# A gated recurrence computed chunk by chunk with carried states, with its inputs, transposes and gate rows kept on chip

### Which function is being tuned?

```python
gate_input = jnp.concatenate([q, k, v], axis=-1)   # q = layernorm(x), k = v = ctx
igate = gate_input @ ig_kernel + ig_bias
fgate = gate_input @ fg_kernel + fg_bias
...
log_fg = jax.nn.log_sigmoid(fg)
cums = jnp.concatenate([jnp.zeros((B, NH, 1), log_fg.dtype), jnp.cumsum(log_fg, axis=-1)], axis=-1)
fg_mat = cums[..., :, None] - cums[..., None, :]
...
log_D = fg_mat + ig[..., None, :]
max_log_D = jnp.max(log_D, axis=-1, keepdims=True)
D = jnp.exp(log_D - max_log_D)
qk = jnp.einsum('bnsd,bntd->bnst', qh, kh) / jnp.sqrt(jnp.float32(DH))
C = qk * D
normalizer = jnp.maximum(jnp.abs(C.sum(-1, keepdims=True)), jnp.exp(-max_log_D))
h = jnp.einsum('bnst,bntd->bnsd', C / (normalizer + EPS_BACKEND), vh)
...
hn = (h - mean) * jax.lax.rsqrt(var + NORM_EPS) * outnorm_weight
...
x = x + jnp.tanh(g_xattn[0]) * hn
x = x + jnp.tanh(g_ffn[0]) * _L0_ffn_ref(...)          # eight routed experts
x = x + jnp.tanh(g_xattn[1]) * _L1_xattn_ref(...)      # scores = tril(ctx @ ctx.T) @ q
x = x + jnp.tanh(g_ffn[1]) * _L1_ffn_ref(...)          # two local-attention layers
```

### Which lines change?

Normalize: all sixteen loads are issued at once, the transposes and the context stay in SBUF, the gates are made as rows (64 output rows, 512 columns; each batch's weights stand in a zeroed window, so that all batches add up in one PSUM bank), and GpSimd writes the values with each head's mean taken away, so that the mean of the output need not be subtracted later. Scan: it reads the gate rows where they lie, and adds the factors that carry a state from one 128-token chunk to the next. Mlstm: sixteen steps of one batch and two heads. Each head has four diagonal 128 x 128 blocks only; what lies below them comes from a 64 x 65 state for each chunk (keys scaled on GpSimd, the recurrence on VectorE). The head's normalization is folded into one factor: sums of squares on ScalarE, the output weight and the addition to x on GpSimd. The loops of this phase and of retrieval are unrolled, and retrieval reads the context transposes from SBUF.

```diff
+        X = [R.sb(f"x{b}", [NT, D]) for b in range(B)]
+        XN = [R.sb(f"xn{i}", [NT, D]) for i in range(3)]
+        C, VE, XT, CT = K.ctok, K.vc, K.xnT, K.ctxT
...
+        Wz = R.sb("gate_weights", [B, 2 * KD, 2, BH])
...
+        gates = banks[B - 1]
...
+                for b in range(B):
+                    sp.dma_start(C[:, b], cb[b]).then_inc(c_in[b], 16)
+                    sp.dma_start(X[b][:], xb[b]).then_inc(x_in[b], 16)
...
+                    for i in range(NT):
+                        nc.gpsimd.tensor_tensor(VE[:, b, i, :, 0:DH], C[:, b, i, :].rearrange("p (h d) -> p h d", h=H),
+                                                vmean[b][:, i, :].unsqueeze(2).broadcast_to([P, H, DH]), ALU.add).then_inc(centred, 1)
...
+                def gate(b):
+
+                    for k in range(2 * KD):
+                        name, T = ("xT", XT) if k < KD else ("cT", CT)
+                        pe.wait_ge(*ring.moved(0, (name, b, k % KD)))
+                        mm = nc.tensor.matmul(gates[0:2 * BH, :], Wz[:, b, k].rearrange("p g r -> p (g r)"), T[:, b, k % KD, :],
+                                              start=False, stop=(b == B - 1 and k == 2 * KD - 1))
+                    return mm
...
+                for b in range(B + 1):
+                    if b < B:
+                        pe.wait_ge(c_in[b], 16)
+                        turned("cT", b, C[:, b])
+                    if b == 1:
+                        pe.wait_ge(ones_set, 1)
+                        pe.wait_ge(b_in, 32)
+                        nc.tensor.matmul(gates[0:2 * BH, :], bias[:].rearrange("p g b h -> p (g b h)"), ones[:], start=True, stop=False)
+                        pe.wait_ge(wg, 2 * B)
+                    if b >= 2:
+                        gate(b - 2)
+                    if b >= 1:
+                        pe.wait_ge(*normed.at(0, NT * b))
+                        turned("xT", b - 1, XN[(b - 1) % 3])
+                gate(B - 1).then_inc(gated, 1)
...
+                last = blocks(m)[:, 0:NT - 1, P - 1:P].broadcast_to([BH, NT - 1, P])
+                nc.vector.tensor_tensor(we[:], last, blocks(m)[:, 1:NT, :], ALU.subtract).then_inc(steps_ready, 1)
+                nc.vector.tensor_tensor(Fm[:], F[:], m[:], ALU.add).then_inc(summed, 1)
...
+                sp.wait_ge(carried, 1)
+                sp.dma_start(K.w_d[:, :], w[:].rearrange("p t n -> p (t n)")).then_inc(kept, 16)
+                sp.wait_ge(kept, 32)
...
+    STEPS = [(b, g) for b in range(B) for g in range(H // 2)]
+    N_STEPS, LAG = len(STEPS), 1
+    W, C_ = DH + 1, NT - 1
...
+                def rows(b):
+
+                    if b >= 2:
+                        sp.wait_ge(decay, 4 * (b - 1))
+                    for g in range(H // 2):
+                        sp.dma_start(MB[b % 2][:, 2 * g:2 * g + 2, :], mb[b, 2 * g * S:(2 * g + 2) * S].partition_broadcast(P)).then_inc(m_in[b % 2][g], 16)
+                    if b >= 2:
+                        sp.wait_ge(stated, 2 * (b - 1))
+                        sp.wait_ge(carried, 2 * (b - 1))
+                    for a in range(2):
+                        sp.dma_start(WB[b % 2][a * DH:(a + 1) * DH], cwb[b, a].partition_broadcast(DH)).then_inc(w_in[b % 2], 16)
...
+                    for a in range(2):
+                        if n >= 2:
+                            act.wait_ge(*ring.moved(0, ("qk", n - 2, a)))
...
+                def sums(n):
...
+                        if b >= 1:
+                            act.wait_ge(vared, b)
+                    for a in range(2):
+                        act.wait_ge(*ring.ready(0, ("pv", n, a)))
+                        bank = ring.bank(("pv", n, a))[:, 0:NT * W].rearrange("p (t w) -> p t w", t=NT)
+                        nc.scalar.activation(SQ[:, 2 * g + a], bank[:, :, 0:DH], ACT.Square).then_inc(squared, 1)
+                        nc.scalar.activation(NS[b % 3][:, 2 * g + a], bank, ACT.Copy).then_inc(*ring.out(("pv", n, a)))
...
+                def keys(b):
+
+                    nc.gpsimd.tensor_tensor(K.ctok[:, b, 0:C_].rearrange("p t (h d) -> p t h d", h=H), K.ctok[:, b, 0:C_].rearrange("p t (h d) -> p t h d", h=H),
+                                            K.ucol[:, :, b, :].unsqueeze(3).broadcast_to([P, C_, H, DH]), ALU.mult).then_inc(keyed, 1)
...
+                def mask(n):
+
+                    pool.wait_ge(decay, 2 * n + 2)
+                    diag = DT[n % 2][:].rearrange("p a (t n) -> p (a t) n", n=P)
+                    nc.gpsimd.affine_select(out=diag, in_=diag, compare_op=ALU.is_ge, fill=0.0, base=0,
+                                            pattern=[[0, 2 * NT], [1, P]], channel_multiplier=-1).then_inc(masked, 1)
...
+                def weigh(b):
...
+                    nc.gpsimd.tensor_tensor(hh, hh, wt[:].rearrange("p (h d) -> p h d", h=H).unsqueeze(2).broadcast_to([P, H, NT, DH]), ALU.mult).then_inc(weighed, 1)
...
+                def add(b):
...
+                    old = X[b % 3][:].rearrange("p t (h d) -> p h t d", h=H)
+                    nc.gpsimd.tensor_tensor(old, old, NS[b % 3][:, :, :, 0:DH], ALU.add).then_inc(x1, 1)
...
+                def power(b):
+
+                    pool.wait_ge(vared, b + 1)
+                    nc.gpsimd.tensor_tensor(rstd[:], var[:], K.half[:, 0:H * NT].rearrange("p (h t) -> p h t", h=H), ALU.pow).then_inc(powed, 1)
...
+                def queries(n):
...
+                    nc.vector.scalar_tensor_tensor(out=QW[n % 2][:], in0=K.xnT[:, b, g, P:S], scalar=float(DH) ** -0.5,
+                                                   in1=WB[b % 2][:, g, :], op0=ALU.mult, op1=ALU.mult).then_inc(carried, 1)
...
+                def scores(n):
+
+                    v.wait_ge(masked, n + 1)
+                    for a in range(2):
+                        name = ("qk", n, a)
+                        v.wait_ge(*ring.ready(0, name))
+                        nc.vector.scalar_tensor_tensor(out=CM[n % 2][:, a, :], in0=ring.bank(name)[:], scalar=float(DH) ** -0.5,
+                                                       in1=DT[n % 2][:, a, :], op0=ALU.mult, op1=ALU.mult).then_inc(*ring.out(name))
...
+                def states(n):
...
+                    then(nc.vector.tensor_copy(CS[n % 2][:, 0, :], bank[:, 0, :]))
+                    then(nc.vector.scalar_tensor_tensor(out=CS[n % 2][:, 1, :], in0=CS[n % 2][:, 0, :], scalar=WB[b % 2][:, g, P - 1:P],
+                                                        in1=bank[:, 1, :], op0=ALU.mult, op1=ALU.add))
+                    ins = nc.vector.scalar_tensor_tensor(out=CS[n % 2][:, 2, :], in0=CS[n % 2][:, 1, :], scalar=WB[b % 2][:, g, 2 * P - 1:2 * P],
+                                                         in1=bank[:, 2, :], op0=ALU.mult, op1=ALU.add)
...
+                def floors(b):
...
+                    then(nc.vector.scalar_tensor_tensor(out=den[:], in0=n, scalar=-1.0, in1=n, op0=ALU.mult, op1=ALU.max))
+                    then(nc.vector.scalar_tensor_tensor(out=q[:], in0=den[:], scalar=1.0e-6, in1=K.nlcol[:, :, b, :].rearrange("p t h -> p h t"),
+                                                        op0=ALU.add, op1=ALU.max))
+                    then(nc.vector.reciprocal(r[:], q[:]))
+                    nc.vector.scalar_tensor_tensor(out=rr[:], in0=r[:], scalar=1.0 / DH, in1=r[:], op0=ALU.mult, op1=ALU.mult).then_inc(*step.up())
+                    v.wait_ge(squared, 4 * (b + 1))
+                    nc.vector.tensor_reduce(ss[:], SQ[:], AX, ALU.add).then_inc(*step.up())
...
+                def scale(b):
...
+                    nc.vector.tensor_tensor(hh, hh, gain[:].unsqueeze(3).broadcast_to([P, H, NT, DH]), ALU.mult).then_inc(scaled, 1)
...
+                queries(0)
+                for n in range(N_STEPS + 3):
+                    if n < N_STEPS:
+                        scores(n)
+                        states(n)
+                    if n + 1 < N_STEPS:
+                        queries(n + 1)
+                    b = n // 2
+                    if n % 2 == 1 and n < N_STEPS + 2:
+                        if b >= 1:
+                            floors(b - 1)
+                    if n % 2 == 0 and b >= 2:
+                        scale(b - 2)
...
+                        banks = [ring.take(pe, 0, ("qk", n, a)) for a in range(2)]
+                        for i in range(NT):
+                            for a in range(2):
+                                rows = slice(a * DH, (a + 1) * DH)
+                                mm = nc.tensor.matmul(banks[a][:, i * P:(i + 1) * P], K.ctxT[rows, b, g, i * P:(i + 1) * P], K.xnT[rows, b, g, i * P:(i + 1) * P],
+                                                      start=True, stop=True)
...
+                        for j in range(C_):
+                            for a in range(2):
+                                h = 2 * g + a
+                                mm = nc.tensor.matmul(bank[a * DH:(a + 1) * DH, j * W:(j + 1) * W], K.ctok[:, b, j, h * DH:(h + 1) * DH], K.vc[:, b, j, h, :],
```

(176 more changed lines are left out.)

409 lines of the change are left out of this document (174 added, 235 removed).

### What did one profiled run look like?

The page is one execution under the profiler, slowest core; times in us unless marked ns, Lnnn a source line. Parts: engine busy times, 40 slices in busy tenths (PEclk is TensorE's granted clock), DMA queues, the critical chain, the costliest instruction groups (busy, mean ns, idle before and its releaser), DMA issues.

```text
span 2274.6 us, 36822 instructions
## 1 busy us (share of the span) xinstructions
PE 1764.1 (78%) x10664; PEld 1420.8 (62%) x10664; DVE 1416.5 (62%) x4185; ACT 852.8 (37%) x2211; POOL 763.8 (34%) x671
## 2 busy tenths in 40 slices
PE   6678763225647588898899898897889889889888
PEld 6656553214425466686686676676678667667667
DVE  2468876764116687567558558657756755865864
ACT  2223211001201057337337337424733733733742
POOL 1023322302752265136116207305513512620630
PEclk8588875555878789999899999998999989999999
DMA  6265414102534420010010010030001001001001
GB/s 222 77 185 149 131 54 131 38 0 68 109 49 150 161 91 20 20 39 20 19 39 20 10 48 20 10 109 28 20 20 39 20 20 39 20 11 47 20 11 47
DMA packets 128835, 132.37 MB, mean 58 GB/s; under 512 B 34188, under 2 KB 118880, under 8 KB 127616
## 3 DMA queue, kind: packets, MB, share of 16 engines
q1 hardware_dynamic: 86400, 79.39, 11.6%
q10 hardware_dynamic: 36096, 42.08, 5.3%
q0 software_dynamic: 6144, 8.52, 2.3%
HBM read 82.56 MB, written 47.42 MB: 57 GB/s over the span
## 4 chain that ended last, share of the span: by engine, by line
PE 46%; DVE 9%; issue 5%; ACT 4%; DMA 0%; ACTq 0%; DVEq 0%; POOL 0%; POOLq 0%; SPq 0%; PEldq 0%
PE layer_bank L124 11%; PE layer_bank L125 10%; PE layer_bank L126 10%; PE layer_bank L2005 4%; PE layer_bank L1992 4%; PE layer_bank L1978 4%; ACT layer_scores L1829 2%; PE layer_bank L1902 2%; DVE layer_o L1651 1%; DVE layer_o L1652 1%; PE layer_bank L1920 1%; DVE layer_probsT_r L1709 1%; PE layer_bank L1886 1%; DVE layer_ss L1613 1%; DVE layer_scores L1581 1%
## 5 line engine op out<-in xcount | busy, mean ns | idle before, releaser
L1515 POOL TENSOR_TENSOR layer_along_t<-layer_along_t,layer_scores 128x1024 f32<-128x1024 f32 x64 | 174.1, 2720 | 369.2 <-DVE layer_scores L1582 363.9
L1829 ACT ACTIVATE layer_scores<-layer_scores,layer_nmax 128x256 f32<-128x256 f32 (+1 forms) x512 | 240.0, 474 | 64.2 <-DVE layer_nmax L1678 64.2
L1678 DVE CUSTOM_DVE_ANT_0 layer_scores<-layer_bank,layer_mask 128x256 f32<-128x256 f32 (+1 forms) x512 | 169.8, 387 | 50.4 <-PE layer_bank L1978 45.1
L124 PE MATMUL layer_bank<-layer_wqkv_high,layer_hT 128*128 128x512 f32 x384 | 159.4, 415 | 32.4 <-DVE layer_wqkv_low_r L1567 24.2
L1992 PE MATMUL layer_bank<-keep_ident,layer_scores 128*128 128x128 f32 x896 | 133.2, 289 | 53.0 <-DVE layer_o L1652 24.6
L1858 ACT ACTIVATE layer_scores<-layer_bank,layer_b_g 128x512 f32<-128x512 f32 x96 | 66.0, 687 | 262.0 <-PE layer_bank L126 262.0
L1992 PEld LDWEIGHTS layer_bank<-keep_ident,layer_scores 128*128 128x128 f32 x896 | 99.4, 145 | 96.2 <-issue 35.4
L125 PE MATMUL layer_bank<-layer_wqkv_low_r,layer_hT 128*128 128x512 f32 x384 | 154.1, 401 | 0.0
L126 PE MATMUL layer_bank<-layer_wqkv_high,layer_oT 128*128 128x512 f32 x384 | 153.9, 401 | 0.0
L124 PE MATMUL layer_bank<-layer_hT,layer_w_high 128*128 128x512 f32 (+1 forms) x352 | 140.5, 399 | 15.5 <-DVE layer_oT L1666 15.5
L1534 POOL TENSOR_TENSOR layer_scores<-layer_scores,layer_rden 128x256 f32<-128x256 f32 (+1 forms) x128 | 103.1, 826 | 134.4 <-DVE layer_rden L1625 134.4
(11 more groups left out here) (300 smaller groups left out, 4569.7 us busy)
## 6 DMA issues: line engine op xcount, KB each, us to landing
layer_y<-y SPq DMA_DIRECT2D x18, 512.0 KB, 3.8
mlstm_m<-running_max SPq DMA_DIRECT2D x8, 1024.0 KB, 9.3
layer_along_t<-x SPq DMA_DIRECT2D x16, 512.0 KB, 4.4
y<-layer_o ACTq DMA_DIRECT2D x16, 512.0 KB, 3.6
out<-layer_along_t ACTq DMA_DIRECT2D x16, 512.0 KB, 4.0
expert_rows<-router_row ACTq DMA_DIRECT2D x8, 528.0 KB, 4.6
nrm_ctx<-ctx SPq DMA_DIRECT2D x8, 512.0 KB, 7.7
nrm_x<-x SPq DMA_DIRECT2D x8, 512.0 KB, 7.8
```

Source lines behind the costliest of these rows:

```text
L124: nc.tensor.matmul(out, wh, dh, start=start, stop=False)
L1515: nc.gpsimd.tensor_tensor(T1[i][:], T1[i][:], T2[i], ALU.add).then_inc(*roped.up())
L1678: ins = nc.vector.tensor_tensor_reduce(SM[k % RB][:, c, own, :], psum[:, own, :], mask[:, own, :], -1.0, 3.0e38, ALU.add, ALU.min, nmax[k ...
L1829: ins = nc.scalar.activation(x, x, ACT.Exp, bias=nmax[k % RB][:, c:c + 1], scale=-1.0, accum_out=den[k % RB][:, c:c + 1])
```

### How long did it take before?

| What | Value |
|---|---|
| median of three runs | 2273.22 us |
| time of the profiled execution | 2276.31 us |
| span of its trace | 2274.6 us, 36822 instructions |
| busy share: TensorE, VectorE, ScalarE, GpSimd | 78%, 62%, 37%, 34% |
| mean granted TensorE clock | 0.863 of full speed |
| normalize and scan phases | 0 to about 107 us |
| mlstm phase | about 107 to 342 us |
| DRAM read and written | 82.56 and 47.42 MB |

### What was predicted before the run?

GpSimd was taken to bound the new mlstm phase, where VectorE bounded the old. Gains of 101 us (mlstm), 29 (normalize and scan) and 4 (retrieval) sum to about 134 us, giving 2140 us, range 2100 to 2190.

### Faster or slower?

Change in run time: -5.3%.

The kernel takes 2152.59 us (median of four runs, 2149.55 to 2155.03) against 2273.02 us before: the ratio is 0.9471, with a 95% interval from 0.9457 to 0.9486. The profiled execution took 2155.03 us, with a span of 2153.3 us.

What follows compares the result with a forecast made beforehand.

Steps and rivals of the forecast that it cites:

- the removal of the blocks below the diagonal: Mlstm phase: VectorE's product of scores and decay falls from 54.1 us to about 22 us, with 512 columns instead of 1280.
- The step of 7 us: Mlstm phase: a step of two heads takes 7 us with hand-offs between five engines; sixteen steps are 112 us.
- GpSimd's 5.8 us with hand-offs: Mlstm phase: GpSimd's mask, batch passes and power take about 5.8 us a step and bound it; 7 us with hand-offs.
- VectorE's own work: Mlstm phase: VectorE was estimated at 4.9 us for a step of two heads.
- TensorE's 4.4 us: Mlstm phase: TensorE at 4.4 us a step, by 0.21 us a block product and 0.13 a value product.
- Fill and drain of the mlstm phase: Mlstm phase: 8 us to fill and 14 to drain, beside 112 us of steps, making 134 us against 235.
- Normalize and scan: Start of the kernel: 64 us and a scan of 14, together 78 us against 107.
- The 54 us of TensorE in normalize: Normalize: 128 transposes at 0.21 us and 32 gate products at 0.85 us need 54 us at the full clock.
- Retrieval and all else after the router's start: Retrieval starts without its load, a gain of perhaps 4 us.
- The strongest way to the other side: Engines wait round decay and square buffers: 16 us a step, half clock, mlstm 278 us, kernel 2309 us; chance of slower 0.04.

### Why was the prediction right?

**Direction and size.** 2140 us were forecast, in a range from 2100 to 2190, and 2152.59 us were measured. The forecast gain was 134 us, the measured one 120. The main source of the gain and the limit of the new step were not the forecast ones, so that the sum came so close is in part luck.

**The main cause of the outcome.** The kernel is faster mainly because the heads are normalized once for a batch instead of one by one on VectorE: with that alone undone the kernel took 2219.99 us, and its mlstm phase 210.7 us instead of 144.0. Second come the dense gate products and on-chip inputs of normalize and scan, which end 29 us earlier by the traces; neither was undone alone. The carried states, which give the change its name, are worth 6.7 us of the phase: with the whole triangle made again the phase took 150.7 us and the kernel 2159.62 us. That 6.7 us is one trace against one, and the intervals of the two kernels' times overlap. Of the 90 us that the mlstm phase lost, these two undone parts make up about 73; what the remaining 17 us owe to inputs that need not be loaded again, and what to the parts working together, was not isolated.

**Where the prediction named the wrong earner.** It began with the removal of the blocks below the diagonal and gave a price to that alone, VectorE's product of scores and decay falling from 54 to about 22 us; the normalization by batch, which earned most, had no price of its own. The fall came (20.5 us), but queries and states take 26.3 us of VectorE in its place, about 5 us of it standing still. On TensorE the removed work did count: with the whole triangle TensorE was busy without a gap at a granted clock of 1.00 and a batch of two steps took 13.9 us. With the states TensorE has less to do, but a batch took 14.4 us at 0.67, because VectorE, standing still beside GpSimd, needs that long. The gain of the chunks went into this new wait: with two of GpSimd's passes replaced by writes, most batches took 11.5 us.

**The step of 7 us.** A step of two heads was forecast as GpSimd's 5.8 us with hand-offs, and measured as 7.2. The size was right and the reason only half so: GpSimd's length alone does not set it. What the prediction missed is that a VectorE operation with both inputs in SBUF stands still while GpSimd makes a pass that reads SBUF: a product of 16 elements took 2.1 us beside GpSimd's addition and 0.18 us beside its writes. When GpSimd's two passes of 1024 elements were replaced by writes that lasted as long but read nothing, VectorE's busy time in a batch fell from 13.3 to 8.6 us and the batch from 14.4 to 11.5, or 5.8 us a step, with GpSimd busy nearly all of it; leaving the passes out altogether gave 11.0. The 11.5 us came at granted clocks of 0.93 to 1.00; one batch at 0.52 took 12.6. So 5.8 us is near the limit that GpSimd would set, and it is luck that the 1.2 us allowed for hand-offs came near the 1.4 us that the standstill costs.

The Trainium skill has the rule of this standstill in "SBUF — State Buffer": by its section "Who interferes with whom" a VectorE instruction with two SBUF inputs contends with a GpSimd instruction that reads SBUF and not with one that only writes, and by its section "SBUF: two separate sides" whichever starts first holds the shared ports for its whole length. The traces here agree with both, by the 2.1 and the 0.18 us, but not for every GpSimd instruction: GpSimd's power (the inverse root of each head's variance) too reads SBUF and lasts 2.9 us, and a VectorE product of 384 columns with both inputs in SBUF ran inside it in 0.56 us, its shortest time.

**The terms that were mis-sized.** VectorE's own work was put at 4.9 us a step and is 4.3, with the standstill 6.7; TensorE's 4.4 us were right at the full clock (4.3) and are 7.9 at half of it, which the changed kernel was granted for much of the phase (0.64 on average). Fill and drain of the mlstm phase, before its first scores are multiplied by the decay and after TensorE's last product, were put at 8 and 14 us and took 11.8 and 23.7: after the last product (199.4 us) two batches still had to go through sums, power, gain, weight and addition, one after another. That is 13.5 us more than forecast; the sixteen steps between took 108.6 us instead of 112, since the first and last batches are shorter than the steady ones, and the phase came out 10 us longer. Normalize and scan were put at 78 us and took 79. The 54 us of TensorE in normalize came as 52, at a granted clock of 1.00 up to the last gate products at 67 us: the transposes took 20.6 us instead of 27, the gate products 31.7 instead of 27. Retrieval and all else after the router's start gave 2.3 us by the two traces (1932.5 to 1930.2), where 4 were forecast; the runs of one kernel lie up to 5.5 us apart, so this term is not settled. The strongest way to the other side, a step of 16 us in which the engines wait for each other, did not come.

### What carries over to other kernels?

When a change joins a new algorithm with a rearrangement of small operations, price the two apart: here the normalization by batch, with 536 fewer VectorE instructions, was worth 66.7 us of the phase, and the smaller count of products 6.7. Work taken off the engine that sets a loop shortens it only down to the next limit: here TensorE went from busy without a gap at a granted clock of 1.00 to a clock of 0.67, and the loop was no shorter. Look for what the freed engine now waits on. Work moved to GpSimd is not free for VectorE: count GpSimd's passes that read many elements of SBUF as time in which VectorE's operations with two SBUF inputs stand still; those with one input in PSUM went on.

### What did the runs show of the hardware?

The standstill goes both ways: GpSimd's scaling of the keys took 1.46 to 1.48 us when VectorE left it alone and 2.44 us behind a VectorE pass over 1024 elements. It fell on operations beside the mask too: a small step of 16 elements took 1.06 us there and 0.18 us elsewhere. It moved with the work: with both passes on VectorE, these took 1.99 and 2.38 us instead of about 1.2. It is not bound to two SBUF tensors: with each head normalized by itself, four VectorE steps on one tensor and two columns of scalars took 2.98 us instead of 0.96 beside GpSimd's mask and scaling. And it did not come with GpSimd's power, beside which VectorE's scaled queries kept their 0.56 us. This power takes 1.06 us for 4 elements in a partition and 2.91 us for 16.
